# Two buffers for the bf16 parts of the projections; q, k, v with the next tile turned between two products and normalised two tiles ahead

### What is the reference?

```python
# first layer: x is layer-normalised, then
xp = silu(x @ W_in.T)
k_all, v_all, q_all = proj(W_k), proj(W_v), proj(W_q)     # proj(W) = xp @ W.T, 8 heads of 32
beta_all = sigmoid(proj(W_beta) + b_beta)
kn = k / (norm(k) + 1e-06)                                # the scan over time uses kn, v, q, beta
...
# third layer: content is the layer-normalised x
Q, K, V = content @ Wq, content @ Wk, content @ Wv        # 16 heads of 16
alpha = softmax(Q @ K.T / sqrt(16)); Y = tril(alpha) @ V
```

### Which lines change?

In the projections `parts` gets a second buffer, used by turns, with a semaphore for the stores of each. In the q, k, v phase `xlT` gets a second buffer; TensorE turns tile n+1 between the q and the k products of tile n; ScalarE copies it behind the first part of q; VectorE normalises tile n+2 between the two rests of tile n, and the square roots on ScalarE go with it. The program of SyncE in that phase is left as it is. Lines that only pass an index are left out here.

```diff
@@ project_phase
-        parts = sb("parts", [P, 3, 2048], BF16)
+        parts = sb("parts", [P, 2, 3, 2048], BF16)
...
+        vb_stored = [sem(f"s_vbst{e}") for e in (0, 1)]
...
-                    sp.dma_start(at.rearrange("t u z k c -> t (u z k) c"), part[:, :, x]).then_inc(vb_stored, 16)
+                    sp.dma_start(at.rearrange("t u z k c -> t (u z k) c"), part[:, :, x]).then_inc(vb_stored[tt % 2], 16)
...
-            def first_part(n):
-                wait(act, vb_stored, n * 32)
+            def first_part(n, e, uses):
+                wait(act, vb_stored[e], uses * 32)
...
@@ qkv_phase
-        xlT = sb("xlT", [P, 2, T])
+        xlT = sb("xlT", [P, 2, 2, T])
...
         def tiles(eng, start, body):
             start(0, 0)
+            start(1, 1)
             with eng.Fori(0, NB // 2 - 1) as m:
                 for e in (0, 1):
-                    body(m * 2 + e, e, m, lambda: start(m * 2 + e + 1, 1 - e))
-            body(NB - 2, 0, NB // 2 - 1, lambda: start(NB - 1, 1))
+                    body(m * 2 + e, e, m, lambda: start(m * 2 + e + 2, e))
+            body(NB - 2, 0, NB // 2 - 1, lambda: None)
...
@@ TensorE
+            def tile(n, e, turn_ahead):
+                pe.wait_ge(xlT_done, done(n, 1))
+                queries_or_keys(n, e, 0)
+                if turn_ahead:
+                    turn(n + 1)
+                queries_or_keys(n, e, 1)
+                values(n, e)
...
@@ VectorE
             def tile(n, e, m, next_row):
-                next_row()
                 for x in (0, 1):
                     dve.wait_ge(p1, done(n, x + 1, 2))
                     dve.wait_ge(p3, done(n, x - 1, 2))
                     nc.vector.tensor_tensor(rest[:, x], pqk[:, x], parts[:, e, x, 0], ALU.subtract).then_inc(rest1, 1)
+                    if x == 0:
+                        next_row()
...
@@ ScalarE
+            def put_turned(n, e, reused=True):
                 act.wait_ge(xl_turned, done(n, 1))
-                act.wait_ge(v_done, done(n, 0))
-                nc.scalar.copy(xlT[:], pa[:]).then_inc(xlT_done, 1)
-                next_row()
+                if reused:
+                    act.wait_ge(v_done, done(n, -1))
+                nc.scalar.copy(xlT[:, e], pa[:]).then_inc(xlT_done, 1)
+
+            def tile(n, e, m, turn_ahead, deviations_ahead):
                 act.wait_ge(qk_stored[e], done(m, 0, 12 * 16))
...
+                act.wait_ge(qk_done, done(n, 1, 2))
+                nc.scalar.copy(parts[:, e, 0, 0], pqk[:, 0]).then_inc(p1, 1)
+                if turn_ahead:
+                    put_turned(n + 1, 1 - e)
+                act.wait_ge(rest1, done(n, 1, 2))
+                nc.scalar.copy(parts[:, e, 0, 1], rest[:, 0]).then_inc(p2, 1)
+                if deviations_ahead:
+                    deviations(n + 2, e)
+                act.wait_ge(qk_done, done(n, 2, 2))
+                nc.scalar.copy(parts[:, e, 1, 0], pqk[:, 1]).then_inc(p1, 1)
+                act.wait_ge(rest1, done(n, 2, 2))
+                nc.scalar.copy(parts[:, e, 1, 1], rest[:, 1]).then_inc(p2, 1)
                 act.wait_ge(v_done, done(n, 1))
                 act.wait_ge(v_stored, done(n, 0, 16))
                 nc.scalar.copy(vout[:], pv[:]).then_inc(v_put, 1)
```

More of the change, by code:

```diff
@@ L438, in project_phase @@
         part1, rest1, part2, part3, passed = map(sem, ("s_part1", "s_rest1", "s_part2", "s_part3", "s_pass"))
-        k_stored, q_stored, kn_stored, vb_stored = map(sem, ("s_kst", "s_qst", "s_knst", "s_vbst"))
+        k_stored, q_stored, kn_stored = map(sem, ("s_kst", "s_qst", "s_knst"))
+        vb_stored = [sem(f"s_vbst{e}") for e in (0, 1)]
         jobs = [(W_in, lambda k, r: w_in[:, k, r * P:r * P + P]),
@@ L499, in store_parts @@
                 sp.sem_inc(passed, 1)
-                part = parts[:].rearrange("p s (q x c) -> p (s q) x c", q=4, x=2)
+                part = parts[:, tt % 2].rearrange("p s (q x c) -> p (s q) x c", q=4, x=2)
                 for x, dst in enumerate((vR, bR)):
                     at = dst[tt * P:tt * P + P, bass.ds(B // 4, 1), bass.ds(B % 4, 1)]
-                    sp.dma_start(at.rearrange("t u z k c -> t (u z k) c"), part[:, :, x]).then_inc(vb_stored, 16)
+                    sp.dma_start(at.rearrange("t u z k c -> t (u z k) c"), part[:, :, x]).then_inc(vb_stored[tt % 2], 16)
             def step(m, b):
@@ L518, in _ @@
             steps(sp, step)
-            for s in (k_stored, q_stored, kn_stored, vb_stored):
-                sp.wait_ge(s, (32 if s is vb_stored else 16) * TILES)
+            for s in (k_stored, q_stored, kn_stored, *vb_stored):
+                sp.wait_ge(s, 16 * TILES)
         @block.gpsimd
@@ L623, in statistics, with first_rest @@
                     nc.vector.bn_aggr(mv[:, b], stats[:, b]).then_inc(aggr_done, 1)
-            def first_rest(n):
+            def first_rest(n, e):
                 dve.wait_ge(part1, n + 1)
@@ L629, in first_rest, with last_part @@
                 flat = vb[:].rearrange("p q x b c -> p (q x b c)")
-                nc.vector.tensor_tensor(rest[:], flat, parts[:, 0], ALU.subtract).then_inc(rest1, 1)
-            def last_part(n):
+                nc.vector.tensor_tensor(rest[:], flat, parts[:, e, 0], ALU.subtract).then_inc(rest1, 1)
+            def last_part(n, e):
                 dve.wait_ge(part2, n + 1)
-                nc.vector.tensor_tensor(parts[:, 2], rest[:], parts[:, 1], ALU.subtract).then_inc(part3, 1)
+                nc.vector.tensor_tensor(parts[:, e, 2], rest[:], parts[:, e, 1], ALU.subtract).then_inc(part3, 1)
             def squares(n):
@@ L685, in step @@
                 if valid(m, b - 1):
-                    first_rest(n - 1)
+                    first_rest(n - 1, 1 - e)
                 if valid(m, b):
@@ L698, in step @@
                 if valid(m, b - 1):
-                    last_part(n - 1)
+                    last_part(n - 1, 1 - e)
                 if valid(m, b):
@@ L719, in first_part, with second_part @@
                 act.sem_inc(passed, 1)
-                nc.scalar.copy(parts[:, 0], vb[:].rearrange("p q x b c -> p (q x b c)")).then_inc(part1, 1)
-            def second_part(n):
+                nc.scalar.copy(parts[:, e, 0], vb[:].rearrange("p q x b c -> p (q x b c)")).then_inc(part1, 1)
+            def second_part(n, e):
                 act.wait_ge(rest1, n + 1)
-                nc.scalar.copy(parts[:, 1], rest[:]).then_inc(part2, 1)
+                nc.scalar.copy(parts[:, e, 1], rest[:]).then_inc(part2, 1)
             def square_k(n):
@@ L764, in step @@
                     beta(n - 1)
-                    first_part(n - 1)
+                    first_part(n - 1, (b - 1) % 2, m * 2 + (b - 1) // 2)
                 if valid(m, b):
@@ L775, in step @@
                 if valid(m, b - 1):
-                    second_part(n - 1)
+                    second_part(n - 1, (b - 1) % 2)
                 if valid(m, b):
@@ L1642, in _, with turn @@
             credit(pe, [(xl_turned, 1), (qk_done, 2), (v_done, 1)])
-            def turn(n, e):
+            def turn(n):
                 pe.wait_ge(xl_done, done(n, 4, 4) + 4)
@@ L1650, in turn, with queries_or_keys, values @@
                 mm.then_inc(xl_turned, 1)
[L1652 to L1661, removed]
+            def queries_or_keys(n, e, x):
+                pe.wait_ge(rest1, done(n, x - 1, 2))
+                for c in range(2):
+                    for k in range(2):
+                        wx = wq4[:, k, c * P:c * P + P] if x == 0 else w[:, 1, k, c * P:c * P + P]
+                        mm = nc.tensor.matmul(pqk[:, x, c], wx, xlT[:, e, k], start=(k == 0), stop=(k == 1))
+                mm.then_inc(qk_done, 1)
+            def values(n, e):
                 pe.wait_ge(v_put, done(n, 0))
@@ L1664, in tile @@
                     for k in range(2):
-                        mm = nc.tensor.matmul(pv[:, t], xlT[:, k, t * P:t * P + P], w[:, 2, k], start=(k == 0), stop=(k == 1))
+                        mm = nc.tensor.matmul(pv[:, t], xlT[:, e, k, t * P:t * P + P], w[:, 2, k], start=(k == 0), stop=(k == 1))
                 mm.then_inc(v_done, 1)
-                next_row()
-            tiles(pe, turn, tile)
+            def tile(n, e, turn_ahead):
[5 more added lines that the diff above has]
+                values(n, e)
+            turn(0)
+            with pe.Fori(0, NB // 2 - 1) as m:
+                for e in (0, 1):
+                    tile(m * 2 + e, e, True)
+            tile(NB - 2, 0, True)
+            tile(NB - 1, 1, False)
         @block.vector
@@ L1714, in deviations @@
                 nc.scalar.activation(std[:], mv[:, :, 1], ACT.Sqrt, bias=eps[:]).then_inc(std_done, 1)
-            def tile(n, e, m, next_row):
+            def put_turned(n, e, reused=True):
                 act.wait_ge(xl_turned, done(n, 1))
-                act.wait_ge(v_done, done(n, 0))
-                nc.scalar.copy(xlT[:], pa[:]).then_inc(xlT_done, 1)
-                next_row()
+                if reused:
```

(14 more changed lines are left out.)

### What did one profiled run look like?

How to read it: one execution, slowest core, us unless ns; L and a number is a source line. 1 busy time by engine, 2 the same in 40 slices (tenths; PEclk the granted TensorE clock), 3 DMA queues, 4 the chain that set the end, 5 groups by cost and what they waited for, 6 DMA issues and landing times. The chain is left out here.

```text
span 7660.4 us, 158862 instructions
## 1 busy us (share of the span) xinstructions
PE 6777.0 (88%) x56168; PEld 3698.8 (48%) x56168; DVE 4670.2 (61%) x7496; ACT 3835.0 (50%) x6068; POOL 2945.7 (38%) x2820
## 2 busy tenths in 40 slices
PE   8888699999999999989549978899999999973699
PEld 4444355555555555547336645333333333342466
DVE  6666566666666666658541146677777777765311
ACT  4555355555555555556522134466666666644211
POOL 0000677777777777741114300122222222220243
PEclk9999899999999999999769999899999999986799
DMA  4554443333432334227311146433333333252111
GB/s 134 165 156 155 69 60 44 46 45 41 62 46 40 45 46 55 36 43 217 110 35 58 49 149 207 134 87 84 83 88 82 85 84 83 75 186 83 43 58 44
DMA packets 1238752, 653.47 MB, mean 85 GB/s; under 512 B 650422, under 2 KB 1213116, under 8 KB 1238332
## 3 DMA queue, kind: packets, MB, share of 16 engines
q1 hardware_dynamic: 1219900, 597.26, 32.9%
q0 software_dynamic: 18432, 50.36, 2.1%
HBM read 360.34 MB, written 285.51 MB: 84 GB/s over the span
## 5 line engine op out<-in xcount | busy, mean ns | idle before, releaser
L312 ACT ACTIVATE state<-acc 128x1024 f32<-128x1024 f32 x1024 | 1048.8, 1024 | 1020.1 <-PE acc L244 1020.1
L297 DVE TENSOR_TENSOR acc<-acc,state 128x1024 f32<-128x1024 f32 x1024 | 1262.5, 1233 | 481.9 <-PE acc L216 462.0
L1994 DVE TENSOR_REDUCE atmx<-atqp 128x2 f32<-128x1024 f32 x1024 | 1252.6, 1224 | 404.1 <-PE atqp L1913 350.5
L2048 ACT ACTIVATE atal<-atkp 128x512 f32<-128x512 f32 x2048 | 1114.1, 599 | 681.3 <-PE atkp L1922 679.9
L244 PE MATMUL acc<-dm,kr 64*128 64x256 f32 x8192 | 1131.0, 392 | 17.7 <-issue 15.8
L192 POOL TENSOR_SCALAR kz<-kbuf,negq 128x512 f32<-128x512 f32 x256 | 655.8, 2562 | 638.9 <-PE acc L244 625.2
L244 PEld LDWEIGHTS acc<-dm,kr 64*128 64x128 f32 x8192 | 786.5, 187 | 88.6 <-issue 19.3
L1892 POOL TENSOR_SCALAR_AFFINE_SELECT atlow<-atal 128x512 f32<-128x512 f32 x512 | 324.8, 634 | 1214.1 <-ACT atal L2048 1214.1
L198 POOL TENSOR_SCALAR kr<-krow,rowaq 128x512 f32<-128x512 f32 x512 | 790.9, 1582 | 0.0
L1922 PE MATMUL atkp<-atqk 99*128 99x512 bf16 x2048 | 692.6, 387 | 53.5 <-DMA atqk<-atrow 3.7
L299 DVE TENSOR_TENSOR dm<-ret,colm 128x256 f32<-128x256 f32 x1024 | 435.1, 425 | 424.0 <-PE ret L226 424.0
(11 more groups left out here) (356 smaller groups left out, 9607.9 us busy)
## 6 DMA issues: line engine op xcount, KB each, us to landing
qk_dram<-prparts SPq DMA_DIRECT2D x384, 128.0 KB
atqk<-qk_dram SPq DMA_DIRECT2D x256, 192.0 KB, 3.0
atqk<-qk_dram SPq DMA_DIRECT2D x256, 128.0 KB, 2.8
v_rows_dram<-parts SPq DMA_DIRECT2D x32, 768.0 KB, 4.2
b_rows_dram<-parts SPq DMA_DIRECT2D x32, 768.0 KB, 6.5
rows<-v_rows_dram SPq DMA_DIRECT2D x64, 384.0 KB
rows<-b_rows_dram SPq DMA_DIRECT2D x256, 96.0 KB
xt<-in_L_attn_a_x_dram SPq DMA_DIRECT2D x32, 512.0 KB, 6.2
```

What stands on the lines that cost most here:

```text
L297: nc.vector.tensor_tensor(acc[:, u], acc[:, u], state[:, par, u], ALU.mult).then_inc(scaled_ready[u], 1)
L312: nc.scalar.activation(state[:, 1 - par, u], acc[:, u], ACT.Tanh).then_inc(state_ready[u], 1)
L1994: nc.vector.tensor_reduce(mx[:, e, 0, 2 * c:2 * c + 2], qp[:, c % 2], AX_X, ALU.max, negate=True).then_inc(mx_done, 1)
L2048: nc.scalar.activation(al[:, s, h], kp[:, w % 2], ACT.Exp).then_inc(ex_done, 1)
```

### How long did it take before?

| what | us |
|---|---|
| median of 3 runs | 7654.54 (7653.83 to 7661.63) |
| the profiled execution: its own time | 7662.13 |
| its span | 7660.4 |
| PE busy | 6777.0 (88%) |
| VectorE (DVE) busy | 4670.2 (61%) |
| ScalarE (ACT) busy | 3835.0 (50%) |
| GpSimd (POOL) busy | 2945.7 (38%) |
| projections: first to last first-part copy (L720, 32 tiles) | 55.5 to 765.9 |
| q, k, v: first to last copy of the turned tile (L1720, 32 tiles) | 4452.4 to 4850.3 |

### Did it help?

Change in run time: +2.1%.

The changed kernel takes 7813.41 us (median of 4 runs, 7807.66 to 7814.74) against 7654.18 us in the same comparison: 1.0207 times the time of before, 95% interval 1.0192 to 1.0222, or 159 us more. Its profiled execution took 7813.3 us, with a span of 7811.6 us, 151 us above the span of before.

What follows compares the result with a forecast made beforehand. The prediction took TensorE to bound the projections and a loop through SyncE's stores and load to bound q, k, v: 7654.5 - 110 + 286 = 7830 us, with 7790 to 7875 us in 8 of 10 cases.

Steps and rivals of the forecast that it cites:

- The projections gain 110 us: Projections: ScalarE's 4.88 us store wait goes, TensorE becomes the limit; 3.5 us less per tile, about 110 us.
- In q, k, v a loop closes through SyncE: q, k, v: load of n+2 waits behind stores of n-1; 22.7 us per tile against 12.84, about 286 us more.
- The sum, 7830 us: Whole kernel: 7654.5 - 110 + 286 = 7830 us; chance of slower 0.92.
- The way to not slower: q, k, v: load does not gate, TensorE sets pace, 1.5 us less per tile, about 7500 us; faster 0.06.

### Why was the prediction right?

The main cause of the measured outcome: in q, k, v the change makes the copy of a tile's values wait for the normalising of the tile two ahead, whose load SyncE issues only behind the twelve stores of the tile before. That closes a loop of 21.8 us per tile, where a tile took 12.7 us, and costs 275 us by the traces, more than twice the 125 us that the second buffer saves in the projections. With the load alone moved ahead of the stores, the changed kernel took 7507.6 us instead of 7813.4; with the load after six of the twelve stores, 7678.0 us; with the change to the projections alone, the kernel took 7532.8 us.

What the change did to the loop is seen in the order of the programs. In the kernel before the same work is a loop too, but over two tiles: the load of tile n+1 is issued behind the stores of n-2, and its rows are normalised ahead of the values of n. By an estimate from the timeline of that kernel (11.2 us from value store to load, 4.4 landing, 10.0 from the statistics to the next value store, less 1.5 in which VectorE waited for other work) it takes about 24 us, and two tiles have 25.5. The change normalises n+2 at that place and leaves the load where it was, so the loop has one tile for nearly the same work. The load moved ahead of the stores gives it two tiles again.

Step by step:

- *The projections gain 110 us, since the store of the parts leaves the chain and TensorE becomes the limit.* Right in mechanism, a little short in size. The first to the last tile took 125 us less, 4.04 us per tile; TensorE's gap of 2.09 us and the 1.80 us by which its next eight products were slow had been counted as 3.5 of their 3.89, and all of it was to be had, as TensorE is now busy 581 of 585 us. More than a third of that gain is clock: for the same 1956 instructions TensorE's busy time fell by 47 us, from 628.4 to 581.2, while the granted clock of the stretch rose from 0.94 of full speed to 1.00 and TensorE's waits for ScalarE fell from 73.9 us to 0.5. The Trainium skill (TensorE: Matmul & The Clock Gate, Part 1) states two levels, 1.2 and 2.4 GHz, chosen by how busy the array has been. The trace agrees: the eight products behind the gap took 5.40 us and those without it 3.60, and in q, k, v after the change eight transposes behind a wait of 8.93 us took 1.97 us instead of 1.04.
- *In q, k, v a loop closes through SyncE.* That is, the load waits behind twelve stores, these for the copied values, and these for the rows of the load before. Right, and each of its three pieces was measured: value store to load 10.86 us (counted as 11.2), landing 3.96 us (4.37), statistics to the next value store 7.01 us (7.2); 21.8 us in place of 22.7. Why the landing was shorter is not shown: the DMA engines were less busy, at 0.39 of the time instead of 0.65, but by medians it moved only from 4.4 to 4.2 us. The term came to 275 us by the traces, and to 281 us by the times, instead of 286. One detail was off: the loop was called open in the kernel before, where it ran as well, over two tiles.
- *The sum, 7830 us.* 17 us above the measured 7813.4. By the times, with the change to the projections run alone, the gain was 122 us and the loss 281 us: the one had been taken 12 us too small, the other 5 us too large, and both errors went the same way.
- *The way to not slower, about 7500 us, if the load does not gate the rest and a tile takes 1.5 us less.* It did not happen. The kernel with the load moved ahead of the stores came near that number, 7507.6 us, but in part by luck: a tile of q, k, v took 0.8 us less than before and not 1.5 (11.9 against 12.7 us), and the projections gained 12 us more than counted. What then ends a tile is SyncE's issuing beside TensorE: 0.39 + 0.40 + 10.06 us of issues in a round of 11.67 us, with TensorE busy 359.5 of the stage's 369.5 us.

The turn of the next tile hidden between two products, which the change to q, k, v was about on TensorE, shows a gain only with the load moved as well. Against the kernel with the projections alone changed, the two together save 7532.8 - 7507.6 = 25 us, 0.8 us per tile, where TensorE used to wait 1.3 us per tile for the turned copy. What the load moved ahead would have saved in the old order was not run, so the share of the turn in these 25 us stays open.

The Trainium skill (DMA: Bandwidth & Descriptors, Issuing engines are not separate DMA queues) calls the time that the sequencer takes to initiate a DMA "usually small relative to the DMA itself". In this stage it is not small, and the measurement decides: twelve issues of 128 KB hold SyncE for 9.75 us of a round of 21.8 us, while the DMA engines are 39% busy, and the load was issued 0.3 us after the last of them. With the DMA engines 65% busy, in the kernel with the load ahead, twelve issues took 10.06 us, hardly more.

### What carries over to other kernels?

When a consumer is moved a tile ahead, look at who issues its load, and at what stands in front of the load on that issuing engine: here work was put ahead on three engines, and the loop closed through SyncE, which was left as it was. Write the loop down as a sum from one store to the next before counting any gain, and count the tiles that it spans before and after the change; here rows of the old trace gave 22.7 us for one tile, and 21.8 were measured. The second buffer paid what it took off the limiting engine, gap and slow clock together, not the wait that it removed elsewhere: ScalarE lost a wait of 4.88 us per tile, and a tile became 4.04 us shorter, which is the idle and the slow time that TensorE lost.

### What did the runs show of the hardware?

- An issue of a store of 128 KB in rows of 1 KB holds SyncE for about 0.8 us (12 in 9.75 us, 6 in 4.72 us), the load of 512 KB for 0.39 us: twelve such stores cost more of SyncE's time than any other issue in the stage.
- The time from issue to landing of the 512 KB load differed between the kernels: median 4.2 us with twelve stores ahead of it and none right behind, 5.1 us with six ahead and six behind. With the store of the values and twelve stores behind it, it was 4.4 us in the kernel before and 4.6 us with the load moved ahead, so the number of stores behind it does not explain the difference; its cause stays open.
- In the stretched q, k, v stage the granted clock fell from 1.00 to 0.81 as TensorE waited 8 to 9 us a tile for the normalised rows; the eight transposes behind that wait took 1.97 us instead of 1.04 us. No cost of it is seen in the stage, as in the round read from the timeline the k and the v product of a tile were finished some 14 us before ScalarE took them up.
